# One flow of attention tiles across batches in a vision transformer layer: maxima in half tiles, the class key in columns, VectorE adding to the tokens

## Chip, cores and metric

One Trainium2 chip, one core. The metric is the device time of one execution in microseconds (us), as the median of several runs.

## What is computed

Four images (batches) of 1024 tokens of 64 numbers, and one class token each: a Fourier patch embedding, one attention with a cosine bias, and a mixture of eight experts of which each token takes two.

```python
h = _L0_tok_ref(x, L0_tok_W)                                   # (4, 1024, 64)
h = jnp.concatenate([jnp.broadcast_to(cls_tok, ...), h], axis=1)
h = h + _L0_attn_ref(_layernorm(h), Wq, bq, Wk, bk, Wv, bv, beta)
h = h + _L0_ffn_ref(_layernorm(h), Wg, bg, W1, b1, W2, b2)
...
Q, K, V = (x @ W.T + b for W, b in ...)
attn = einsum('bst', Q, K) / sqrt(d)
bias = sum_n beta[n] * cos(2 * pi * |s - t| / T_n)
scores = softmax(attn + bias)
out = einsum('bst,bte->bse', scores, V)
...
top_w, top_i = top_k(xf @ Wg + bg, 2); top_w = softmax(top_w)
out += w_dense[:, e] * (gelu(xf @ W1[e] + b1[e]) @ W2[e] + b2[e])   # for e in range(8)
```

## The kernel before

Five engines run queues of their own, written out by hand and tied by semaphores. The order of instructions in each queue is fixed, so an instruction that waits holds up all behind it.

**Set-up (0 to 96 us).** The images are loaded and embedded batch by batch; queries (QA, QB) and keys (KA, KB) are made as high and low fp16 parts. Beside it the scores' maxima of batch 0 are found.

**Attention (96 to 212 us).** Softmax subtracts the maximum of each query, which is a row of QA that joins in the score product, so all maxima of a batch must be there before its first score tile. A batch has 8 key tiles t of 128 keys by 1024 queries. For each, TensorE makes the scores (4 products of 512 columns, `scores`, L1331) into banks 0 and 1 or 2 and 3; ScalarE takes the exponential twice, once to fp16 (Phi, L561) and once to fp32 (P32, L566); GpSimd subtracts them (Plo, L1099); TensorE multiplies by the values (`values_high` L1345, 16 products of 65 columns; `values_low` L1352, 8) and adds up in banks 4 and 5. Scores run two tiles ahead.

**The next batch's maxima.** Beside this, TensorE makes the plain scores of the next batch in banks 6 and 7, half a query tile (512 keys) to a bank (`turn`, L1303), and VectorE reduces each half (L823). A bank is written again only after its reduction: `own` waits for it, in the queue of TensorE. `TURNS` says which turns stand in which tile: 0 and 1 are scores of the class key and maxima of the class query, 2 to 9 the tiles, 10 the row of maxima (L1311, after VectorE's last reduction), which ScalarE copies to QA (L553) before the next batch's first scores. Turn 11 is the class key's row of scores (L1320), ScalarE's exponential of it is Pc (L574), and `class_values` (L1360) adds its product with the class value, in fp32, at the end of the batch.

**End of a batch.** `normalise` divides by the sums (L850, L855) and so frees banks 4 and 5; GpSimd adds to the tokens (L1091). The second layernorm of a batch runs within the next one (L697, L699, L705, L710).

**The last batch** has no next one. In its place `LAST_SIDE` puts work of the experts beside the tiles: class scores and sums, T0 to T2 (transposed norms, L1398; ScalarE L592; VectorE L860), G0 (the gate of the first three batches: L1406, then VectorE L876 to L898).

**Experts (212 to 364 us).** For each batch 8 steps u of two hidden tiles (`hidden`, L1508 to L1511; gelu L638) and two output products (`outputs`, L1528). In the first batch `BEFORE` and `AFTER` put the rest of the preparation into the steps, before and after the outputs: T for norms, G1 the gate of the remaining tiles, W for transposed weights (L1412, copied by ScalarE L599), S for weights spread over partitions (L1538), "hidden" and "outputs" of the class token. Each first waits, in TensorE's queue, until the item before it has been taken out of banks 6 and 7 (`taken`): a W by ScalarE's copy, a T by VectorE's low part.

## Time and profile before

| | us |
|---|---|
| median of 3 runs | 370.71 |
| the runs | 370.76, 363.52, 370.71 |
| the profiled execution | 365.66 |
| its span, first to last instruction | 363.8 |
| mean granted TensorE clock in it | 0.948 |

The profiled execution lies between the fastest run and the other two. The span is 1.9 us less than its time; a change is summed against these.

### The profile page before, as it was taken

To read this page: it belongs to the slowest core of one execution; us is meant where nothing else is said; L and a number is where in the kernel's file an instruction comes from. 1 tells how busy PE (TensorE), PEld (TensorE's weight loads), DVE (VectorE), ACT (ScalarE), POOL (GpSimd) and SP (SyncE) were. 2 spreads that over 40 slices of the span, in tenths; PEclk is the share of its full clock that TensorE was granted. 3 is DMA by queue.
4 is the path that set the end of the run, shared out by engine and by line. 5 is a ranking of instruction groups with operands and counts; after the bars stand their busy time and mean duration, and the time that the engine had idled before them with its cause. 6 is when DMAs were issued, how large, how long until landed. Compare 5 with 4: busy or idle time off the path is not lost. (4 is left out here: it accounts for less than half of the span.)

```text
span 363.8 us, 6422 instructions
## 1 busy us (share of the span) xinstructions
PE 306.1 (84%) x2489; PEld 145.0 (40%) x2489; DVE 158.1 (43%) x254; ACT 206.3 (57%) x239; POOL 133.4 (37%) x85
## 2 busy tenths in 40 slices
PE   2499979947499979898976978987899999999995
PEld 2324414324246545645654832432333224223323
DVE  3352176661565088259358853164212212111213
ACT  1122716564767457648696447784565674676560
POOL 1002062274268268487696542020220340222031
PEclk9999989996789698989999989998999999999999
DMA  8999910000000000000000000000001001000101
GB/s 171 280 348 245 217 26 2 0 0 3 0 2 2 0 1 0 0 0 0 0 4 0 5 1 2 0 2 0 0 2 29 0 2 28 3 0 2 30 0 31
DMA packets 17718, 13.03 MB, mean 36 GB/s; under 512 B 7680, under 2 KB 17282, under 8 KB 17696
## 3 DMA queue, kind: packets, MB, share of 16 engines
q1 hardware_dynamic: 13092, 8.27, 10.1%
q10 hardware_dynamic: 4604, 4.45, 4.7%
q8 instruction: 16, 0.26, 0.3%
q14 instruction: 6, 0.05, 0.0%
HBM read 11.67 MB, written 1.05 MB: 35 GB/s over the span
## 5 line engine op out<-in xcount | busy, mean ns | idle before, releaser
L1099 POOL TENSOR_TENSOR xs<-xs 128x1024 f16<-128x1024 f32 x32 | 69.5, 2188 | 27.1 <-ACT xs L566 24.5
L1115 POOL TENSOR_TENSOR xs<-xs 128x1024 f32<-128x1024 f32 x11 | 26.0, 2364 | 106.5 <-DVE xs L996 106.5
L638 ACT ACTIVATE xs<-ps,b_sb 128x1024 f32<-128x1024 f32 x32 | 33.9, 1110 | 26.9 <-PE ps L1511 26.6
L561 ACT ACTIVATE xs<-ps 128x1024 f16<-128x1024 f32 x32 | 32.5, 1017 | 26.6 <-PE ps L1331 26.0
L996 DVE TENSOR_TENSOR xs<-ps,xs 128x512 f32<-128x512 f32 x30 | 19.3, 685 | 58.2 <-PE ps L1528 44.3
L1150 PE MATMUL ps<-xs,G 128*64 128x512 f32 x128 | 33.2, 644 | 5.3 <-DMA xs<-x_dram 5.3
L1508 PE MATMUL ps<-FA,WA 128*128 128x512 f16 x128 | 34.3, 389 | 2.7 <-ACT xs L638 2.7
L823 DVE TENSOR_REDUCE mpart<-ps 128x1 f32<-128x512 f32 x48 | 30.6, 684 | 10.3 <-PE ps L1303 9.9
L566 ACT ACTIVATE xs<-ps 128x1024 f32<-128x1024 f32 x32 | 32.5, 1015 | 0.0
L1528 PE MATMUL ps<-xs,w_sb 128*64 128x512 f32 x128 | 32.3, 628 | 0.0
L1331 PE MATMUL ps<-QA,KA 128*128 (+1 forms) x64 | 22.1, 431 | 6.7 <-ACT QA L553 6.7
L638 ACT ACTIVATE QA<-ps,b_sb 128x1024 f32<-128x1024 f32 x16 | 17.0, 1110 | 9.3 <-PE ps L1511 9.3
L1331 PE MATMUL ps<-QB,KB 128*128 (+1 forms) x64 | 22.0, 430 | 0.0
L1508 PEld LDWEIGHTS ps<-FA,WA 128*128 128x128 f16 x128 | 10.3, 99 | 28.7 <-issue 20.1
L1345 PE MATMUL ps<-Vh,xs 128*128 (+1 forms) x256 | 21.0, 197 | 0.5 <-DVE attn L855 0.2
L1303 PE MATMUL ps<-KA,QA 128*128 x48 | 17.1, 404 | 5.2 <-DVE mpart L823 4.9
L638 ACT ACTIVATE QB<-ps,b_sb 128x1024 f32<-128x1024 f32 x16 | 16.9, 1109 | 6.7 <-PE ps L1511 6.7
L1345 PE MATMUL ps<-Vl,xs 128*128 (+1 forms) x256 | 20.5, 197 | 0.0
L1511 PE MATMUL ps<-parts,WB 64*128 64x512 f16 x64 | 19.6, 387 | 0.0
L1510 PE MATMUL ps<-FA,WB 64*128 64x512 f16 x64 | 19.6, 387 | 0.0
L1345 PEld LDWEIGHTS ps<-Vh,xs 128*128 128x128 f16 x256 | 17.9, 100 | 2.2 <-issue 1.2
L1345 PEld LDWEIGHTS ps<-Vl,xs 128*128 128x128 f16 x256 | 17.5, 99 | 0.9 <-issue 0.6
(219 smaller groups left out, 554.2 us busy)
## 6 DMA issues: line engine op xcount, KB each, us to landing
xs<-x_dram SPq DMA_DIRECT2D x4, 1024.0 KB, 18.8
xs<-x_dram ACTq DMA_DIRECT2D x4, 1024.0 KB, 16.9
w1f<-w_dram SPq DMA_DIRECT2D x2, 512.0 KB, 16.6
out_dram<-h_tok SPq DMA_DIRECT2D x3, 256.0 KB
wf_sb<-wf_dram SPq DMA_DIRECT2D x1, 630.0 KB
KA<-ktab_dram SPq DMA_DIRECT2D x4, 128.0 KB, 10.2
w_sb<-w_dram SPq DMA_DIRECT2D x1, 512.0 KB, 18.0
out_dram<-h_tok SPq DMA_DIRECT2D x2, 128.0 KB
```

Of the source, the lines that this page charges most:

```text
L561: nc.scalar.activation(Phi[:, t % PART_RING, :], banks(2 * (t % 2), 2), ACT.Exp).then_inc(phi_done, 1)
L566: nc.scalar.activation(P32[:, t % P_RING, :], banks(2 * (t % 2), 2), ACT.Exp).then_inc(exp_done, 1)
L638: nc.scalar.activation(hid(x), banks(2 * (x % 2), 2), ACT.Gelu, bias=b1_sb[:, n:n + 1], scale=1.0 / WSCALE).then_inc(gelu_done, 1)
L823: nc.vector.tensor_reduce(mpart[:, i, k:k + 1], ps[:, 6 + k, :], AX_X, ALU.max).then_inc(side_free[k], 1)
L1099: nc.gpsimd.tensor_tensor(Plo[:, t % PART_RING, :], P32[:, t % P_RING, :], Phi[:, t % PART_RING, :], ALU.subtract).then_inc(plo_done, 1)
L1115: nc.gpsimd.tensor_tensor(esum, esum, eterm, ALU.add).then_inc(sum_ready, 1)
L1150: last = nc.tensor.matmul(ps[64 * h:64 * h + 64, b % 2, :], G[:, q, a, :], blocks_of(b)[:, a:a + NP, q, 32 * h:32 * h + 32], start=(i == 0 ...
L1331: last = nc.tensor.matmul(ps[:, pair + k, :], KX[:, cols(b, 128 * t, 128)], QX[:, cols(b, 512 * k, 512)], start=(g == 0), stop=(g == 1))
L1345: last = nc.tensor.matmul(sum_tile(i), Phi[:, t % PART_RING, 128 * i:128 * i + 128], VX[:, bass.ds(b * TILES + t, 1), :], start=(t == 0 an ...
L1508: nc.tensor.matmul(ps[:, 2 * o + k, :], WA[:, at[o]:at[o] + 128], FA[:, cols(bb, 512 * k, 512)], start=True, stop=False)
L1510: nc.tensor.matmul(ps[:, 2 * o, :], WB[0:64, at[o]:at[o] + 128], FA[0:64, cols(bb, 0, 512)], start=False, stop=True)
L1528: last = nc.tensor.matmul(ps[64 * o:64 * o + 64, 4 + k, :], w2_sb[:, tile_at(x), :], hid(x)[:, 512 * k:512 * k + 512], start=(u % 2 == 0), ...
```

## The change

- `attend` runs over all batches as one flow. The next batch's maxima are put as 16 single halves into tiles 0 to 5 (`HALVES`), its row of maxima into tile 6, its first scores into tiles 6 and 7. Of the halves of a tile, `halves[1:2]` is issued before the scores, `halves[0:1]` between their first and second pair of products, `halves[2:]` after them.
- The class key: the raw scores of 128 queries to it are a column (already made for the maxima, now of high and low parts); VectorE subtracts the maximum, ScalarE takes the exponential of 8 columns, and one product turns them (split in fp16) into 24 rows (`ckeyT`). `class_values` is then 8 fp16 products with 24 rows in tile 2. The 24-row values (`vsel`) are made once by GpSimd during the set-up. The two fp32 rows of turn 11, Pc, and the fp32 products go.
- The class queries' maxima (turn 1 and its like) go from each batch; one step "class rows" in the last batch finds all four.
- VectorE multiplies by the reciprocal and adds to the tokens in 8 instructions (one per tile of 64 columns); GpSimd's addition and the array `attn` go. The second layernorm moves to later places.
- T2 goes from the last batch to the first expert batch, and G0 covers two batches (16 tiles) instead of three; G1 has 17 instead of 9. W2 and W3 move one place back each.
- Loops over batches on TensorE, ScalarE, VectorE and GpSimd in the attention are written out.

```diff
-        USES = (12, 11)
+        USES = (11, 9)
...
-            return b * USES[bank] + n - 9
+            return b * USES[bank] + n - 8
...
-        GATE_PARTS = (slice(0, (B - 1) * TILES), slice((B - 1) * TILES, ALL))
+        CLASS_AT = 2
+        GATE_PARTS = (slice(0, 2 * TILES), slice(2 * TILES, ALL))
...
-        LAST_SIDE = ("class scores", "T0", "T1", "T2", "G0", "class sums")
...
-        BEFORE = {1: ("W0",), 2: ("S0",), 3: ("W2",), 4: ("S1",), 5: ("G1",), 6: ("S2",), 7: ("W4",)}
-        AFTER = {2: ("W1",), 3: ("T3",), 4: ("T4",), 5: ("hidden",), 6: ("W3",), 7: ("S3", "outputs")}
+        LAST_SIDE = ("class rows", "class scores", "T0", "T1", "class sums", "G0")
...
+        BEFORE = {1: ("W0",), 2: ("S0",), 3: ("T2",), 4: ("S1",), 5: ("G1",), 6: ("S2",), 7: ("W3", "W4")}
+        AFTER = {2: ("W1",), 3: ("T3",), 4: ("T4",), 5: ("hidden",), 6: ("W2",), 7: ("S3", "outputs")}
...
+            def class_key(b):
+                act.wait_ge(ckey_less, b + 1)
+                nc.scalar.activation(ckey[:, 1, :], ckey[:, 0, :], ACT.Exp).then_inc(ckey_exp, 1)
+            def class_key_rows(b):
+                act.wait_ge(side_full[0], side(b, 10, 0))
+                if b:
+                    act.wait_ge(hi_used, PART_RING + (b - 1) * TILES + CLASS_AT + 1)
+                nc.scalar.activation(ckeyT[:, :], ps[0:CROWS, 6, 0:128], ACT.Copy).then_inc(side_free[0], 1)
+            def exponentials(b):
...
                     if t == 0:
-                        act.wait_ge(lo_used, b * TILES + PART_RING)
-                        for k in range(2):
-                            act.wait_ge(side_full[k], side(b, 11, k))
-                            nc.scalar.activation(Pc[:, 512 * k:512 * k + 512], ps[0:1, 6 + k, :], ACT.Exp).then_inc(side_free[k], 1)
-                    if t == 2 and not (isinstance(b, int) and b == 0):
+                        class_key_rows(b)
+                    if t == TILES - 2 and b < B - 1:
+                        row_of_maxima(b + 1)
+                        class_key(b + 1)
+                    if t == TILES - 1 and 0 < b < B - 1:
                         square(N2 + b - 1, 128, TILES)
-                    if last and 1 <= t <= len(LAST_SIDE):
+                    if t == 3 and b == B - 1:
+                        square(N2 + b - 1, 128, TILES)
+                    if b == B - 1 and 1 <= t <= len(LAST_SIDE):
                         beside(LAST_SIDE[t - 1])
...
             act.sem_inc(exp_done, SCORE_RING)
             row_of_maxima(0)
+            class_key(0)
             take_transposed(B, SEQ)
-            exponentials(0, first=True)
-            row_of_maxima(1)
-            with act.Fori(1, B - 1) as b:
+            for b in range(B):
                 exponentials(b)
-                row_of_maxima(b + 1)
-            exponentials(B - 1, last=True)
             gate_exponentials(0)
...
                 else:
                     for k in range(2):
-                        dve.wait_ge(side_free[k], side(b, 9, k))
+                        dve.wait_ge(side_free[k], side(b, 8, k))
                 nc.vector.tensor_reduce(mneg[:, :], mpart[:, :, :], AX_X, ALU.max, negate=True).then_inc(m_ready, 1)
-                nc.vector.tensor_reduce(QA[64:65, bass.ds(CLS + b, 1)], mcls[:, 0:3], AX_X, ALU.max, negate=True).then_inc(mcls_ready, 1)
...
+                dve.wait_ge(m_ready, b + 1)
+                dve.wait_ge(ckey_exp, b)
+                nc.vector.tensor_tensor(ckey[:, 0, :], mpart[:, :, 2], mneg[:, :], ALU.add).then_inc(ckey_less, 1)
+            def split_class_key(b):
+                dve.wait_ge(ckey_exp, b + 1)
+                nc.vector.tensor_copy(ckey16[:, 0:2 * TILES].rearrange("p (r t) -> p r t", r=2),
+                                      ckey[:, 1, :].unsqueeze(1).broadcast_to([128, 2, TILES])).then_inc(ckey_hi, 1)
+                dve.wait_ge(ckey_hi, b + 1)
+                nc.vector.tensor_tensor(ckey16[:, 2 * TILES:CROWS], ckey[:, 1, :], ckey16[:, 0:TILES], ALU.subtract).then_inc(ckey_lo, 1)
...
+            def class_row_maxima():
+                dve.wait_ge(side_full[0], side(B - 1, 10, 0) + 1)
+                nc.vector.tensor_reduce(mcls[:, 0:2], ps[:, 6:8, :], AX_X, ALU.max).then_inc(rows_max, 1)
+                dve.wait_ge(rows_max, 1)
+                for b in range(B):
+                    nc.vector.tensor_reduce(QA[64:65, CLS + b:CLS + b + 1], mcls[32 * b:32 * b + 1, 0:3], AX_X, ALU.max,
+                                            negate=True).then_inc(mcls_ready, 1)
...
                 nc.vector.reciprocal(rden[:, :].rearrange("p (a i) -> p a i", a=2), sums[:, :, :, D]).then_inc(acc_recip, 1)
                 dve.wait_ge(acc_recip, b + 1)
-                dve.wait_ge(attn_added, b + 1)
-                r = rden[:, :].rearrange("p (a i) -> p a i", a=2).unsqueeze(3).broadcast_to([128, 2, 4, D])
-                nc.vector.tensor_tensor(attn[:, :, :].rearrange("p (a i) d -> p a i d", a=2), sums[:, :, :, 0:D], r, ALU.mult).then_inc(acc_free, 1)
+                for i in range(TILES):
+                    tokens = h_tok[:, b * TILES + i, :]
+                    last = nc.vector.scalar_tensor_tensor(tokens, sums[:, i // 4, i % 4, 0:D], rden[:, i:i + 1], tokens, ALU.mult, ALU.add)
+                last.then_inc(acc_free, 1)
...
+            split_class_key(0)
+            for b in range(B - 1):
+                class_key(b + 1)
+                if b == 2:
+                    tile_maxima(b + 1, 0, 2)
+                    second_scale(0)
+                    tile_maxima(b + 1, 2, TILES)
+                else:
+                    tile_maxima(b + 1, 0, TILES)
                 all_maxima(b + 1)
+                if b > 0:
+                    second_centre(b - 1)
+                split_class_key(b + 1)
+                if b > 0:
+                    norm_variance(N2 + b - 1, 128, TILES)
                 normalise(b)
-            c = B - 2
-            second_centre(c)
-            norm_variance(N2 + c, 128, TILES)
...
+            class_row_maxima()
+            second_scale(1)
+            second_centre(2)
...
+            dve.wait_ge(wcur_cleared, 1)
+            gate_ranks(0)
             normalise(B - 1)
...
+            second_scale(2)
...
...
+            nc.gpsimd.tensor_tensor(vsel[:, :, :], own_hi[:, :].unsqueeze(2).broadcast_to(by_tile),
+                                    vch[:, :].unsqueeze(1).broadcast_to(by_tile), ALU.mult).then_inc(vc_spread, 1)
...
-            def add_attention(b):
-                apart(pool)
-                pool.wait_ge(acc_free, b + 2)
-                tokens = h_tok[:, bass.ds(b * TILES, TILES), :]
-                nc.gpsimd.tensor_tensor(tokens, tokens, attn[:, :, :], ALU.add).then_inc(attn_added, 1)
...
             low_parts(0, 0, TILES)
-            add_attention(0)
-            with pool.Fori(1, B) as b:
-                low_parts(b, 0, 3)
-                rstd(N2 + b - 1, 128, TILES)
-                low_parts(b, 3, TILES)
-                add_attention(b)
+            low_parts(1, 0, TILES)
+            for b in range(2, B):
+                low_parts(b, 0, 1)
+                rstd(N2 + b - 2, 128, TILES)
+                low_parts(b, 1, TILES)
+            rstd(N2 + B - 2, 128, TILES)
...
+            def class_key_turn(b):
+                own(b, 0, 0)
+                class_key_scores(b, 6).then_inc(side_full[0], 1)
+            def tile_turn(b, h):
+                i, k = divmod(h, 2)
+                own(b, 1 + i, k)
+                nc.tensor.matmul(ps[:, 6 + k, :], QA[:, b * SEQ + 128 * i:b * SEQ + 128 * i + 128], KA[:, b * SEQ + 512 * k:b * SEQ + 512 * k + 512],
+                                 start=True, stop=True).then_inc(side_full[k], 1)
+            def row_turn(b):
+                pe.wait_ge(m_ready, b + 1)
+                for k in range(2):
+                    own(b, 9, k)
+                    bank = 6 + k if b else k
+                    for i in range(4):
+                        last = nc.tensor.matmul(ps[64:65, bank, 128 * i:128 * i + 128], mneg[:, 4 * k + i:4 * k + i + 1],
+                                                ident16[:, :], start=True, stop=True)
+                    last.then_inc(side_full[k], 1)
+            def class_key_row_turn(b):
+                pe.wait_ge(ckey_lo, b + 1)
+                own(b, 10, 0)
+                nc.tensor.matmul(ps[0:CROWS, 6, 0:128], ckey16[:, :], ident16[:, :], start=True, stop=True).then_inc(side_full[0], 1)
+            def scores(b, t, between=()):
                 pe.wait_ge(exp_done, b * TILES + t + 1)
@@ -1330,6 +1374,9 @@
                     for k in range(2):
                         last = nc.tensor.matmul(ps[:, pair + k, :], KX[:, cols(b, 128 * t, 128)], QX[:, cols(b, 512 * k, 512)],
                                                 start=(g == 0), stop=(g == 1))
+                    if g == 0:
+                        for h in between:
+                            tile_turn(b + 1, h)
                 last.then_inc(score_done, 1)
...
             def class_values(b):
+                pe.wait_ge(side_free[0], side(b, 10, 0))
+                pe.wait_ge(vc_ready, 1)
+                for i in range(TILES):
+                    nc.tensor.matmul(sum_tile(i), ckeyT[:, :], vsel[:, i, :], start=False, stop=False, skip_group_check=True)
+            def first_scores(b):
                 for k in range(2):
-                    pe.wait_ge(side_free[k], side(b, 11, k))
-                for i in range(TILES):
-                    nc.tensor.matmul(sum_tile(i), Pc[:, 128 * i:128 * i + 128], Vc[:, :],
-                                     start=False, stop=False, skip_group_check=True)
-            def first_scores(b):
-                for k in range(2):
-                    pe.wait_ge(side_free[k], side(b, 10, k))
+                    pe.wait_ge(side_free[k], side(b, 9, k))
                 scores(b, 0)
-                scores(b, 1)
...
+            def attend(b):
+                more = b < B - 1
                 for t in range(TILES):
-                    turns = TURNS[t] if more else []
-                    for n in turns[0:-1]:
-                        turn(b + 1, n)
+                    halves = HALVES[t] if more else ()
+                    if t == 0:
+                        class_key_row_turn(b)
+                        if more:
+                            class_key_turn(b + 1)
+                        scores(b, 2, halves[0:1])
+                        halves = halves[1:]
+                    if more and t == TILES - 2:
+                        row_turn(b + 1)
                     values_high(b, t)
-                    for n in turns[-1:]:
-                        turn(b + 1, n)
+                    if t == CLASS_AT:
+                        class_values(b)
+                    for h in halves[1:2]:
+                        tile_turn(b + 1, h)
                     if not more and t < len(LAST_SIDE):
                         beside(LAST_SIDE[t])
-                    if t + 2 < TILES:
-                        scores(b, t + 2)
+                    if 0 < t < TILES - 2:
+                        scores(b, t + 2, halves[0:1])
+                    elif t == 0:
+                        for h in halves[0:1]:
+                            tile_turn(b + 1, h)
+                    elif more and t == TILES - 2:
+                        first_scores(b + 1)
+                    for h in halves[2:]:
+                        tile_turn(b + 1, h)
                     if t > 0:
                         values_low(b, t - 1)
-                class_values(b)
                 if more:
-                    first_scores(b + 1)
+                    scores(b + 1, 1)
                 values_low(b, TILES - 1)
...
+            def class_rows():
+                pe.wait_ge(side_free[0], side(B - 1, 10, 0))
+                pe.wait_ge(side_free[1], side(B - 1, 9, 1))
+                for b in range(B):
+                    for k in range(2):
+                        last = nc.tensor.matmul(ps[32 * b:32 * b + 1, 6 + k, :], QA[:, CLS + b:CLS + b + 1], KA[:, b * SEQ + 512 * k:b * SEQ + 512 * k + 512],
+                                                start=True, stop=True)
+                last.then_inc(side_full[0], 1)
...
+            HALVES = ((0, 1), (2, 3, 4), (5, 6, 7), (8, 9, 10), (11, 12, 13), (14, 15), (), ())
...
-            with pe.Fori(0, B - 1) as b:
-                attend(b, True)
-            attend(B - 1, False)
+            for b in range(B):
+                attend(b)
```

## Rows read from the trace of the kernel before

**Rows 1.** The page: busy time of the engines, share of the span, instructions.

```profile
PE 306.1 (84%) x2489; PEld 145.0 (40%) x2489; DVE 158.1 (43%) x254; ACT 206.3 (57%) x239; POOL 133.4 (37%) x85
```

**Rows 2.** Timeline of ScalarE: start, length, engine, line, operation, idle before.

```profile
96.96 0.59 ACT L574 ACTIVATE Pc<-ps 1x512 f32<-1x512 f32 x1 [1.76 <-PE ps L1320]
...
98.24 1.00 ACT L561 ACTIVATE xs<-ps 128x1024 f16<-128x1024 f32 x1
...
117.62 1.07 ACT L553 ACTIVATE QA<-ps 1x512 f16<-1x512 f32 x2 [1.05 <-PE ps L1311]
122.64 1.02 ACT L561 ACTIVATE xs<-ps 128x1024 f16<-128x1024 f32 x1 [3.95 <-PE ps L1331]
...
152.14 1.02 ACT L561 ACTIVATE xs<-ps 128x1024 f16<-128x1024 f32 x1 [2.29 <-PE ps L1331]
...
180.21 1.02 ACT L561 ACTIVATE xs<-ps 128x1024 f16<-128x1024 f32 x1 [2.29 <-PE ps L1331]
...
207.84 1.02 ACT L566 ACTIVATE xs<-ps 128x1024 f32<-128x1024 f32 x1
```

**Rows 3.** Timeline of TensorE in batch 0, same columns.

```profile
107.47 0.61 PE L1303 MATMUL ps<-KA,QA 128*128 x2
108.63 0.39 PE L1303 MATMUL ps<-KA,QA 128*128 x1
...
113.14 0.59 PE L1303 MATMUL ps<-KA,QA 128*128 x2
...
115.15 0.59 PE L1303 MATMUL ps<-KA,QA 128*128 x2
...
117.20 0.61 PE L1311 MATMUL ps<-ident,mneg 128*1 128x128 f16 x8 [0.67 <-DVE mneg L833]
```

**Rows 4.** Timeline of VectorE in the same stretch.

```profile
107.89 2.48 DVE L823 TENSOR_REDUCE mpart<-ps 128x1 f32<-128x512 f32 x4 [0.25 <-PE ps L1303]
```

**Rows 5.** Timeline of TensorE, end of batch 0.

```profile
118.08 2.70 PE L1360 MATMUL ps<-Vc,Pc 1*128 1x65 f32 x16
```

**Rows 6.** Timeline of VectorE: the division, and the nearest small instruction.

```profile
181.56 0.69 DVE L855 TENSOR_TENSOR attn<-ps,rden 128x512 f32<-128x512 f32 x1
...
210.02 0.27 DVE L948 SCALAR_TENSOR_TENSOR h_tok<-ps,rcls,h_tok 4x64 f32<-4x64 f32 x1
```

**Rows 7.** Lines L1423, L1435: count, ns min/median/max, first and last start in us.

```profile
L1423 PE MATMUL ps<-QA,KA x32: 163/163/164, 183.2 to 184.8; 128*128 128x1 f16 x32
...
L1435 PE MATMUL ps<-Vh,Pzh x32: 192/196/197, 202.6 to 205.5; 128*4 128x65 f16 x32
```

**Rows 8.** Stretches: from:to, length, TensorE busy (instructions), granted clock, DMA share, GB/s.

```profile
122.00:126.00 4.00, 4.00 (x18) 0.50 0.00 0
...
249.00:254.00 5.00, 5.00 (x20) 0.67 0.00 0
```

**Rows 9.** Timeline of ScalarE in the first expert batch.

```profile
232.78 1.01 ACT L599 ACTIVATE w1f<-ps 64x1024 f16<-64x1024 f32 x1
...
255.05 2.12 ACT L638 ACTIVATE xs<-ps,b_sb 128x1024 f32<-128x1024 f32 x2
```

**Rows 10.** Timeline of TensorE and VectorE in the first expert batch.

```profile
233.84 1.06 PE L1398 MATMUL ps<-ic,xs 128*64 128x128 f32 x8
...
235.99 1.22 DVE L860 TENSOR_TENSOR FA<-ps,FA 64x1024 f16<-64x1024 f32 x1 [6.24 <-ACT FA L592]
...
248.71 0.90 PE L1538 MATMUL ps<-w1f,sel_sb 128*128 128x512 f16 x2 [2.41 <-DVE hcls L973]
...
255.38 1.94 PE L1528 MATMUL ps<-QA,w_sb 128*64 128x512 f32 x8
```

**Rows 11.** Timeline of VectorE: steps of the gate with 24 tiles and with 9.

```profile
202.65 1.76 DVE L881 TENSOR_TENSOR xs<-logits 128x1536 f32<-128x1536 f32 x1
...
242.16 0.23 DVE L876 SCALAR_TENSOR_TENSOR logits<-ps,bg_sb 128x72 f32<-128x72 f32 x1 [0.70 <-PE ps L1406]
...
243.71 0.76 DVE L881 TENSOR_TENSOR xs<-logits 128x576 f32<-128x576 f32 x1
```

More of the change, by code:

```diff
@@ L937, in _ @@
             norm_low(0)
-            second_scale(c)
-            for c in range(1, B - 1):
-                norm_low(c)
-            dve.wait_ge(wcur_cleared, 1)
-            gate_ranks(0)
+            norm_variance(N2 + 2, 128, TILES)
+            norm_low(1)
             mine = h_tok[0:B, B * TILES, :]
@@ L1457, in taken @@
                 n = int(what[1]) if what[1].isdigit() else 0
-                pe.wait_ge(*{"class scores": (cq_exp, 3), "class sums": (cq_added, 1), "hidden": (hcls_biased, 1), "T": (f_lo, n + 1),
+                pe.wait_ge(*{"class rows": (mcls_ready, B), "class scores": (cq_exp, 3), "class sums": (cq_added, 1), "hidden": (hcls_biased, 1), "T": (f_lo, n + 1),
                              "G": (gate_step, GATE_STEPS * n + 1), "W": (wT_copied, n + 1), "S": (spread_copied, n + 1)}[what if len(what) > 2 else what[0]])
@@ L1467, in beside @@
                 held[0] = what
-                {"class scores": class_scores, "class sums": class_sums, "hidden": class_hidden, "outputs": class_outputs,
+                {"class rows": class_rows, "class scores": class_scores, "class sums": class_sums, "hidden": class_hidden, "outputs": class_outputs,
                  "T": lambda: transposed_norm(int(what[1])), "G": lambda: gate(int(what[1])), "W": lambda: transposed_weights(int(what[1])),
                  "S": lambda: spread_weights(0, int(what[1]))}[what if len(what) > 2 else what[0]]()
-            TURNS = [[0, 1], [2, 3], [4], [5, 6], [7], [8], [9], [10]]
+            HALVES = ((0, 1), (2, 3, 4), (5, 6, 7), (8, 9, 10), (11, 12, 13), (14, 15), (), ())
             pe.sem_inc(hi_used, PART_RING)
@@ L1475, in _ @@
             pe.wait_ge(parts_copied, B)
-            turn(0, 10)
+            row_turn(0)
             pe.wait_ge(k_lo, 2)
-            for k in range(2):
-                pe.wait_ge(side_free[k], side(0, 10, k))
-            scores(0, 0)
+            first_scores(0)
             transposed(B, TILES, 128)
```

223 lines of the change are left out of this document (96 added, 127 removed).

## The prediction

> **What bounds the kernel now.** I read the page first: TensorE is busy 84% of the span, ScalarE 57%, VectorE 43%, GpSimd 37% [rows 1]. That average hides the attention, so I read ScalarE's timeline next, since each tile of 128 keys ends in two exponentials. The first exponential of batches 1, 2 and 3 starts at 122.64, 152.14 and 180.21, and the last exponential ends at 207.84 + 1.02 = 208.86 [rows 2]. A batch thus takes 29.5, 28.07 and 28.65 us, while its 16 exponentials of about 1.0 us need some 16.
>
> Two things fill the rest. Between batches ScalarE copies the row of maxima and then waits 3.95 us for the first scores [rows 2]; in that gap stands the fp32 product of the class key, 2.70 us [rows 5]. And within a batch TensorE is the bound where one turn stands in a tile: turns follow each other at 113.14 and 115.15, 2.01 us [rows 3]. Two products of 512 columns show 0.59 to 0.61 against 0.39 for one, so one takes about 0.215 us. Six of them are 1.29, and the other 0.72 are the value products: by their counts 0.48 for `values_high`, 0.24 for `values_low`.
>
> Where two turns stand in a tile, the banks decide. The pair of halves issued at 107.47 is reduced from 107.89, the bank is written again at 108.63 [rows 3], and four reductions take 2.48 with 0.68 for one, that is one each 0.60 [rows 4]. So: 0.42 from issue to the start of the reduction, 0.60 for each reduction in VectorE's queue, 0.14 back to TensorE.
>
> **Part 1: the tiles with three halves.** Tiles 1 to 4 issue halves in the order second, first, third: (3, 2, 4), (6, 5, 7), (9, 8, 10), (12, 11, 13). Even halves use bank 6, odd ones bank 7, and VectorE reduces in the order of the numbers. This closes a loop. Half 5 is issued between the two pairs of scores; VectorE can start on it 0.42 later, then reduces 5, 6 and 7 (1.80); half 9 needs the bank of 7, released 0.14 later; then half 9 itself (0.215) and the first pair of scores (0.43), and half 8 is issued. Sum 0.42 + 1.80 + 0.14 + 0.645 = 3.0 us per tile. TensorE's own path is shorter: half 7 must wait for half 5 (1.16), then 0.215, `values_low` 0.24, `values_high` 0.48, half 9 and two products 0.645, sum 2.74. I take 3.0.
>
> **Part 2: the boundary.** Let z be the end of the last exponential of a batch. Then, on ScalarE, the squares of the layernorm (0.55, as between two instructions of 512 columns) and two exponentials (1.95) to z + 2.5. On TensorE the scores of tile 1, the last low products, the class key's row, the 16 products of the class key's column (32 of the like start in 183.2 to 184.8 together with 32 others, so 0.025 each, 0.4 us [rows 7]) and one pair of scores: the first half goes at about z + 3.8. VectorE's `normalise` starts at z + 2.5 (GpSimd's 2.1 and 0.3 of products): the division was 0.69 [rows 6]. Now it is 8 instructions. The nearest row, 4 partitions by 64 columns, shows 0.27; the lower bound is 0.69 / 8 = 0.09. I take 0.2, so 1.6 + 0.2 for the reciprocal, ending at z + 4.3, while the products that need banks 4 and 5 come at z + 4.7: it costs nothing. At 0.27 it would end at z + 4.9 and cost 0.2 a batch. What hides it is the wait for the class key's copy; GpSimd's addition, off the path, goes for nothing.
>
> The Trainium skill, page VectorE: DVE Perf Modes, section on the TRN2 errata, gives a fixed cost per instruction, 120 cycles plus one per column from PSUM, and warns of many small tiles; by it an instruction is (120 + 64) / 0.96 GHz = 0.19 us, an estimate that agrees with what I take.
>
> Half 2 goes at z + 6.75, then 5, 8 and 11 each 3.0 later, half 14 at 18.75; the last reductions, the negation (0.2) and the row of maxima follow at z + 20.8. From the row's products to its copy 117.20 to 117.62, copies 1.07 [rows 2, 3], the exponential of the class key 0.15: z + 22.45, then tile 7's two exponentials: z' = z + 24.4. ScalarE's queue is in order, so tile 7's exponentials stand behind the row. The boundary as such shrinks from over 5 us to 2.5, but the wait moves ahead of tile 7.
>
> Batch 1: 24.4 instead of 29.5, -5.1. Batch 2: the same, and `second_scale(0)` (1.05, as that step takes in batch 2 of the trace) stands between reductions: 25.4 instead of 28.07, -2.7. Batch 0: the exponential of tile 1 starts at 98.24 after the two of Pc, the first of which waits to 96.96 [rows 2]; now it can start at 96.4. TensorE is at half clock there; I get tile 2 at 99.6, half 2 at 102.5, half 14 at 114.5, z at 120.2, so batch 1 starts at 120.2 instead of 122.64, -2.4. These three carry the removed fp32 product and the removed turns 1 and 11 too; they are not counted again.
>
> **Part 3: the last batch.** "class rows" is 8 products of 0.215 (1.7), then a reduction of 1024 columns (1.2) and four small ones (0.6) before TensorE may go on with the class scores (1.65 [rows 7]); the exponential of tile 3 comes 10.4 after that of tile 0, against 9.1 in the trace. Then T0, T1 (each waits for ScalarE's copy 1.0 and VectorE's low part 1.25), the class sums (2.9 for 96 products [rows 7]) and G0: tiles 4 to 7 at 13.9, 17.3, 22.8, 25.3, the end at 27.2. T2's slot, 4.4, is gone. -1.45. VectorE's gate of 16 tiles ends 0.5 us after the sums are ready, about as before.
>
> The Trainium skill, page TensorE: Matmul & The Clock Gate, Part 3, says that products with outputs at different multiples of 32 partitions run together; by it the class rows take some 0.5 us and the sum would be 1.3 lower. No row here shows it.
>
> **Part 4: the first expert batch.** TensorE's queue is the chain here; each wait adds. (a) T2 stands where W2 stood. T3 starts at 233.84, right after ScalarE's copy of W2 (232.78 to 233.79) [rows 9, 10]. T2 is only taken by VectorE's low part, 1.22 more [rows 10]: +1.3. (b) G1 has 17 tiles. VectorE's chain from 242.16 to the class token's bias is what TensorE waits for at 248.71, 2.41 exposed [rows 10, 11]. A large step goes from 0.76 (9 tiles) by 1.00 per 15 tiles [rows 11] to 1.29: four of them +2.1; about ten small ones +0.07: +0.7; the gate's own products 16 x 0.025 = +0.4. Sum +3.2, all exposed. (c) W3 and W4 are back to back at step 7. ScalarE does two gelus from 255.05 to 257.17 first, then copies W3 (1.0): W4 can start at 258.15, and the outputs at 258.4 instead of 255.38 [rows 9, 10]: +3.0. Together +7.5. (d) After the 2.41 us wait the clock fell to 0.67 on average over 5 us [rows 8]; with longer waits I add one more such stretch: 5 x 0.33 = +1.6, taken 1.5.
>
> **Set-up.** Two row products and a 1.2 us reduction go; GpSimd's six small instructions lie in its idle time before 48 us. Bounds 0 and -1; I take 0, since a wait for the keys' low part bounds that stretch.
>
> **Sum.** -2.4 - 5.1 - 2.7 - 1.45 + 7.5 + 1.5 = -2.6 us on 365.66: 363. The median shown is 5 above the profiled execution; with it the same sum gives 368. I write 365, between them. About 2% is what a measurement of this kernel can tell from no change.
>
> **Rivals.**
> (A) Faster: the halves don't hold TensorE. If VectorE has always drained before, a tile with three halves costs 2.01 + 0.215 = 2.2, which is 0.8 less in 4 tiles of 3 batches: -9.6, to 355. For it: single turns cost 2.01 without a wait [rows 3]. Against: a bank needs 1.16 from issue to release, and each such tile uses one twice. Chance 0.24.
> (B) Faster: the waits of part 4 are covered, because the steps ahead end later or gelus come earlier; -7 gives 357. Against: the 2.41 us in the row. 0.08.
> (C) Slower, one mechanism: the clock. At 122 to 126 TensorE ran at 0.50 after a lull [rows 8]. In the new flow it waits in every tile. At half clock the own work of a tile with three halves, 2.01 + 0.215 = 2.2, becomes 4.4, 1.4 over the 3.0. If half of the 12 such tiles fall under it, +8.4, and 2 to 3 more in the expert batch: 374 to 376. It decides from about six tiles on. 0.14.
> The Trainium skill, page TensorE: Matmul & The Clock Gate, Part 1, says that the clock follows recent activity; the row above agrees.
> (D) The change doesn't do what it says: the 24-row product, or the flow, costs another wait that keeps the old boundary: within 2% of before. 0.04.
>
> **How the numbers follow.** My forecast has 0.50, and alone spans 357 to 371 (bounds: set-up -1, class rows -1.3, clock 0 to +4, handshake 2.74 to 3.2 per tile: -3 to +2.4). The range 352 to 374 takes in A and B and part of C. Faster by over 2%: A 0.20, B 0.05, the forecast's tail 0.06, sum 0.31. Slower by over 2%: C 0.10 and 0.02 of the forecast. Within 2%: 0.57.
>
> **What would show it.** Right: in tiles 3 to 6 of batches 0 to 2 the exponentials start 3.0 apart, with TensorE idle until VectorE's reductions; the first exponentials of batches 1 to 3 at about 120, 144.6 and 170; waits of T3, of the class token's hidden step (over 5 us) and of W4. Wrong: spacings of 2.2; a first expert batch no longer than before; a granted clock at half for tens of us.

## The result, and the profile after

| | before | after |
|---|---|---|
| median of the runs, us | 369.07 (363.52 to 370.76) | 376.32 (375.43 to 377.39) |
| profiled execution, us | 365.66 | 375.43 |
| its span, us | 363.8 | 373.6 |

The ratio after to before is 1.031 (95% interval 1.0253 to 1.0367): slower by 3.1%, where 365 us, no change, was forecast and the range ended at 374. Over all its sets of runs the kernel before spreads over 10 us (360.44 to 370.91), and a ratio leaves out its slow runs, those more than 1.5% above its fastest (here 370.71 and 370.76), so this one is to some 365 us and not to the median of 369.07. Each ratio below is to runs of the kernel before on the same chip in the same set.

The page of the changed kernel first, busy time of the engines. TensorE is busy 6.4 us less than in [rows 1] in a span 9.8 us longer: it idles for 73.9 us instead of 57.7.

```profile
PE 299.7 (80%) x2477; PEld 138.8 (37%) x2477; DVE 155.8 (42%) x285; ACT 204.1 (55%) x239; POOL 134.8 (36%) x87
```

ScalarE's timeline of the changed kernel answers to [rows 2].

```profile
106.96 1.02 ACT L590 ACTIVATE xs<-ps 128x1024 f16<-128x1024 f32 x1 [1.29 <-PE ps L1375]
...
109.98 1.02 ACT L590 ACTIVATE xs<-ps 128x1024 f16<-128x1024 f32 x1 [1.08 <-PE ps L1375]
...
113.00 1.02 ACT L590 ACTIVATE xs<-ps 128x1024 f16<-128x1024 f32 x1 [1.08 <-PE ps L1375]
...
117.64 1.07 ACT L570 ACTIVATE QA<-ps 1x512 f16<-1x512 f32 x2 [2.70 <-PE ps L1358]
...
120.79 1.03 ACT L590 ACTIVATE xs<-ps 128x1024 f16<-128x1024 f32 x1
...
203.91 1.02 ACT L595 ACTIVATE xs<-ps 128x1024 f32<-128x1024 f32 x1
...
271.17 2.12 ACT L665 ACTIVATE xs<-ps,b_sb 128x1024 f32<-128x1024 f32 x2 [4.87 <-PE ps L1574]
```

Tiles with three halves are 3.02 apart, the first pair of them in a batch 3.23 (103.73 to 106.96). The first exponentials of batches 1, 2 and 3 start at 120.79, 148.18 and 175.43: periods of 27.39 and 27.25. The last exponential ends at 204.93, 3.9 sooner than before. The other cut I use is the first gelu of the second pair of batch 1, at 271.17, against 262.41 before. What lies between is the **expert stretch**: 53.55 before, 66.24 after, +12.7. What comes behind it grows by 1.0 (101.4 to 102.4), at the very end: up to 87.5 us behind the cut the gelus of both profiles agree within 0.02 us, and from 365 on the granted clock was 0.69, where before it was 1.00 from 351 to the end. So -3.9 + 12.7 + 1.0 = +9.8, the difference of the spans. Attention gave too little, the first expert batch took too much.

TensorE in the changed kernel: halves 0 and 2 of batch 1, which the sum further down goes by, the class rows, then the waits up to and in the expert stretch.

```profile
125.62 0.39 PE L1348 MATMUL ps<-KA,QA 128*128 128x512 f16 x1 [0.52 <-DVE mpart L835]
...
129.76 0.38 PE L1348 MATMUL ps<-KA,QA 128*128 128x512 f16 x1
...
180.34 0.61 PE L1481 MATMUL ps<-KA,QA 128*1 128x512 f16 x8
...
208.19 0.62 PE L1399 MATMUL ps<-Vh,xs 128*128 128x65 f16 x8 [2.97 <-POOL xs L1148]
...
216.51 0.59 PE L1571 MATMUL ps<-FA,WA 128*128 128x512 f16 x2 [2.10 <-ACT xs L665]
...
234.05 1.06 PE L1457 MATMUL ps<-ic,xs 128*64 128x128 f32 x8 [1.29 <-DVE FA L895]
...
251.54 1.03 PE L1601 MATMUL ps<-w1f,sel_sb 128*128 128x512 f16 x2 [4.64 <-DVE hcls L1013]
252.51 3.49 PE L1591 MATMUL ps<-xs,w_sb 128*64 128x512 f32 x8
...
261.29 0.30 PE L1471 MATMUL ps<-ic,xs 128*64 128x128 f32 x1 [1.90 <-ACT w1f L629]
261.51 2.76 PE L1591 MATMUL ps<-QA,w_sb 128*64 128x512 f32 x8
```

The waits for T2, the gate and W4 are the ones forecast. Two others were not, 2.97 and 2.10. The first of them costs little: in the kernel before, TensorE had the fp32 product of the class key to do there and then waited 1.00.

```profile
208.84 1.99 PE L1360 MATMUL ps<-Vc,Pc 1*128 1x65 f32 x16
211.83 0.62 PE L1352 MATMUL ps<-Vh,xs 128*128 128x65 f16 x8 [1.00 <-POOL xs L1099]
```

From the end of the last exponential to these low products it was 2.97 us before and is 3.26 now. The wait of 2.10 is new. And behind waits the same eight products of 512 columns take 3.49 and 2.76 us; at full clock they took 1.94 [rows 10]. Stretches of TensorE in the changed kernel, columns as in [rows 8]:

```profile
126.00:130.00 4.00, 4.00 (x41) 0.58 0.03 6
...
206.00:211.00 5.00, 2.81 (x16) 0.69 0.00 0
...
218.00:223.00 5.00, 5.00 (x22) 0.66 0.00 0
...
251.50:256.00 4.50, 4.46 (x11) 0.54 0.00 0
...
264.00:270.00 6.00, 4.89 (x40) 0.56 0.00 0
```

VectorE in batches 1 and 2 of the changed kernel:

```profile
123.86 1.62 DVE L882 SCALAR_TENSOR_TENSOR h_tok<-ps,rden,h_tok 128x64 f32<-128x64 f32 x8
125.41 0.15 DVE L835 COPY mpart<-ps 128x8 f32<-128x8 f32 x1
...
139.44 1.89 DVE L841 TENSOR_REDUCE mpart<-ps 128x1 f32<-128x512 f32 x3 [1.13 <-PE ps L1348]
...
157.09 1.84 DVE L737 TENSOR_TENSOR xs<-centred,stats 128x512 f32<-128x512 f32 x1
```

The eight adds cost 1.62, 0.20 each as taken. The copy of the class-key column stands behind them, and the first half waits for it.

Behind the last batch, the reciprocal of `normalise` comes at once behind the gate's steps, where in the kernel before VectorE was done with them and waited 2.20 us for the sums. First the kernel before, then the changed one:

```profile
212.49 0.21 DVE L850 RECIPROCAL rden<-ps 128x8 f32<-128x8 f32 x1 [2.20 <-PE ps L1352]
```

```profile
209.25 1.22 DVE L920 SCALAR_TENSOR_TENSOR xs<-xs 128x1024 f32<-128x1024 f32 x1
210.50 0.21 DVE L878 RECIPROCAL rden<-ps 128x8 f32<-128x8 f32 x1
```

### The profile page after: what moved, and what is told of

The parts are those of the page before. It is cut to its first block and busy times, and to the rows that moved or that the text cites. A ratio compares the mean times of both kernels' runs of the same rounds, so it can differ in the third digit from the quotient of the medians.

```text
span 373.6 us, 6048 instructions
## 1 busy us (share of the span) xinstructions
PE 299.7 (80%) x2477; PEld 138.8 (37%) x2477; DVE 155.8 (42%) x285; ACT 204.1 (55%) x239; POOL 134.8 (36%) x87
## 3 DMA queue, kind: packets, MB, share of 16 engines
HBM read 11.68 MB, written 1.05 MB: 34 GB/s over the span
## 5 line engine op out<-in xcount | busy, mean ns | idle before, releaser
L1375 PE MATMUL ps<-QA,KA 128*128 128x512 f16 x64 | 21.1, 415 | 8.4 <-ACT QA L570 7.2
L1348 PE MATMUL ps<-KA,QA 128*128 128x512 f16 x48 | 19.4, 405 | 7.8 <-DVE mpart L841 6.0
L1392 PE MATMUL ps<-Vh,xs 128*128 128x65 f16 x256 | 21.9, 202 | 1.1 <-DVE h_tok L882 0.9
L1392 PE MATMUL ps<-Vl,xs 128*128 128x65 f16 x256 | 21.7, 201 | 0.0
L1375 PE MATMUL ps<-QB,KB 128*128 128x512 f16 x64 | 21.0, 414 | 0.0
L1392 PEld LDWEIGHTS ps<-Vh,xs 128*128 128x128 f16 x256 | 18.7, 103 | 3.3 <-ACT xs L590 2.1
L1392 PEld LDWEIGHTS ps<-Vl,xs 128*128 128x128 f16 x256 | 18.7, 103 | 1.3 <-issue 1.1
```

The source lines that it names most:

```text
L1375: last = nc.tensor.matmul(ps[:, pair + k, :], KX[:, cols(b, 128 * t, 128)], QX[:, cols(b, 512 * k, 512)], start=(g == 0), stop=(g == 1))
L1392: last = nc.tensor.matmul(sum_tile(i), Phi[:, t % PART_RING, 128 * i:128 * i + 128], VX[:, bass.ds(b * TILES + t, 1), :], start=(t == 0 an ...
```

## The experiments

Edits are to the changed kernel unless said otherwise. The expectations call experiment 3 "the third kernel". The experiments were run in three sets (1 to 4, 5 to 8, 9 to 11), and the changed kernel itself (376.32) in an earlier one. From set to set the mean of the kernel before that the ratios go by lay between 361.8 and some 365 us, so a difference of two times from different sets is good to about 3 us; differences of spans and of stretches in the profiles are given beside them.

**1. The order of the halves.** The loop of 3.0 us per tile comes from issuing halves as second, first, third while VectorE reduces them by number. Here they are issued by number.

```
-                    for h in halves[1:2]:
+                    for h in halves[0:1] if t > 0 else ():
                         tile_turn(b + 1, h)
...
-                        scores(b, t + 2, halves[0:1])
+                        scores(b, t + 2, halves[1:2])
```

> The changed kernel with the halves of a tile issued in the order of their numbers: the first before the scores, the second between the pairs, the third after. If the bank loop sets the pace (TensorE waits for three reductions in each such tile), tiles 3 to 6 of a batch go from 3.02 us apart to 2.2 to 2.4, a batch loses some 2.5 to 3 us, all three 8, and the time is about 368 where the changed kernel has 376. If the clock or ScalarE's order sets the pace, the spacing stays near 3.0 and the time near 376.

Measured: 362.49 us (361.46 to 363.33), ratio 1.0018 (0.9954 to 1.0081). The whole loss against the kernel before is gone. ScalarE's timeline of this kernel:

```profile
107.63 1.02 ACT L590 ACTIVATE xs<-ps 128x1024 f16<-128x1024 f32 x1 [0.76 <-PE ps L1375]
...
109.87 1.02 ACT L590 ACTIVATE xs<-ps 128x1024 f16<-128x1024 f32 x1 [0.31 <-PE ps L1375]
...
112.10 1.02 ACT L590 ACTIVATE xs<-ps 128x1024 f16<-128x1024 f32 x1 [0.29 <-PE ps L1375]
...
115.37 1.07 ACT L570 ACTIVATE QA<-ps 1x512 f16<-1x512 f32 x2 [1.33 <-PE ps L1358]
```

Tiles with three halves are 2.24 apart, the 2.2 that rival A priced, and batches 1 to 3 begin at 118.52, 140.81 and 164.48: periods of 22.3 and 23.7. The bank loop is shown, and so is that the order alone makes it. The time is 13.8 us less and the span 13.3. In batches 0 and 1 the three intervals between tiles with three halves shrink by 0.53, 0.78 and 0.79, and the row of maxima, which waits 1.33 instead of 2.70, gains another 1.37: 3.5 a batch. Batch 2 is 3.6 shorter, so this is 10.5 of the 13.3. The rest isn't the loop: in the first tiles of batch 1 the granted clock was 1.00 at 124 to 128, where the changed kernel had 0.58 at 126 to 130 (1.6), the expert stretch is 64.6 instead of 66.24, the last 0.7 lie in the last batch and the end, and the set-up is 1.2 longer.

**2. The last items as before.** T2 beside the last batch, the gate in 24 and 9 tiles, W2 to W4 where they were, VectorE's and GpSimd's order with them.

```
-GATE_PARTS = (slice(0, 2 * TILES), slice(2 * TILES, ALL))
-LAST_SIDE = ("class rows", "class scores", "T0", "T1", "class sums", "G0")
-... 3: ("T2",), ... 7: ("W3", "W4")   /   6: ("W2",), 7: ("S3", "outputs")
+GATE_PARTS = (slice(0, 3 * TILES), slice(3 * TILES, ALL))
+LAST_SIDE = ("class rows", "class scores", "T0", "T1", "T2", "G0", "class sums")
+... 3: ("W2",), ... 7: ("W4",)        /   6: ("W3",), 7: ("S3", "outputs")
```

> The changed kernel with the side work placed as before: T2 and the gate of 24 tiles in the last attention batch, 9 tiles in the second gate, W2, W3 and W4 one place later. If the work moved into the first expert batch is what made the change slower, the time from the end of the last exponential to the gelus of the second batch falls from 66.2 us by 10 to 12 (back to about 54), the last attention batch grows by 3 to 4 for T2, and the total falls by 6 to 9, to 367 to 370. If that stretch is longer only through the clock of these runs, the waits go but the total stays within 2 us of 376.

Measured: 365.42 us (365.24 to 365.68), ratio 1.01 (1.0046 to 1.0155). The expert stretch is 57.0 instead of 66.24; the span is 9.9 less. The 3.4 us that are left over the kernel before lie ahead of T3, where ScalarE's square makes TensorE wait 4.02. The last batch takes 29.4 with T2 and took 29.5 without it, where 3 to 4 us more were expected.

**3. Both.**

> Both edits together. If they are separate costs on one chain, their gains add: 8 and 7, about 361, 1 to 2 per cent below the kernel before. If they are the same cost seen twice, it gains no more than the better of them.

Measured: 352.98 us (351.46 to 353.64), ratio 0.975 (0.9685 to 0.9815): faster than both kernels. The gains nearly add: -13.8 and -10.9 us from 376.32, together -23.3 (in the spans 13.3, 9.9 and 22.4). One wait stays, and this is ScalarE, then TensorE, of this kernel:

```profile
202.85 0.69 ACT L473 ACTIVATE squares<-centred 128x576 f32<-128x576 f32 x1 [3.10 <-DVE centred L726]
```

```profile
204.68 1.95 PE L1575 MATMUL ps<-FA,WA 128*128 128x512 f16 x4 [3.73 <-ACT xs L665]
```

**4. The kernel before with the new places of the last items.** The mirror image of experiment 2.

> The kernel before with only the side work placed as in the changed kernel (T2 in the first expert batch, gates of 16 and 17 tiles, W2 to W4 moved). If this placement is the cost, the first expert batch grows by 9 to 12 us and the last attention batch falls by 4 (T2's place): 5 to 8 us slower than before, 372 to 376 on a base near 367. If the placement costs only in company with the new flow, it is within 2 us of before.

Measured: 369.79 us (369.32 to 370.39), ratio 1.0222 (1.0163 to 1.028). The expert stretch is 61.96, +8.4 over before. The last batch took 28.8, no less than the 28.65 with T2, where a fall of 4 was expected. Its attention is the old code, and ScalarE's timeline shows what that takes when the clock holds (its granted clock at 118 to 126 was 1.00):

```profile
121.45 1.02 ACT L561 ACTIVATE xs<-ps 128x1024 f16<-128x1024 f32 x1 [2.40 <-PE ps L1330]
...
148.28 1.02 ACT L561 ACTIVATE xs<-ps 128x1024 f16<-128x1024 f32 x1 [2.29 <-PE ps L1330]
...
175.11 1.02 ACT L561 ACTIVATE xs<-ps 128x1024 f16<-128x1024 f32 x1 [2.29 <-PE ps L1330]
```

26.83 twice, not the 29.5 and 28.07 of [rows 2], which held the fall of [rows 8]. The same code in experiment 11's profile gives 26.84 and 26.82. So against the old code undisturbed, the changed kernel's 27.39 and 27.25 are no gain at all. In experiment 11's profile the old attention ends its last exponential at 204.69; the changed kernel ends it at 204.93.

What TensorE did before the fall doesn't tell the two apart. Stretches of experiment 4, then of the kernel before:

```profile
112.00:118.00 6.00, 5.33 (x93) 1.00 0.01 3
118.00:122.00 4.00, 4.00 (x35) 1.00 0.00 0
```

```profile
112.00:118.00 6.00, 5.33 (x99) 1.00 0.01 3
118.00:122.00 4.00, 4.00 (x26) 0.65 0.00 0
```

**5. The square behind the gelus.** Experiment 3, with the gate's weights of batch 0 ahead of the last normalisation on VectorE, and ScalarE's square moved past two steps.

```
+            gate_weights(0)
             normalise(B - 1)
...
-            square(N2 + B - 1, 128, TILES + 1)
             experts(0, first=True)
...
+                    if first and u == 1:
+                        square(N2 + B - 1, 128, TILES + 1)
```

> The third kernel of the first set (halves in number order, T2 and the gate where they were, W2 to W4 as before; 352.98 us) with ScalarE's square of the last 384-column set moved from ahead of the first two gelus to behind them, and the gate's weights of batch 0 ahead of the last batch's normalisation on VectorE. In that kernel the square waited 3.10 us for VectorE's centring and the hidden layer's product behind it waited 3.73 us, with half a clock after it. If that wait stretches the expert part, it goes, and the time is 349 to 352 us. The rival is that the next items (W0, the expert outputs) then wait for the same centring a step later: 352 to 354 us.

Measured: 347.91 us (346.21 to 349.0), ratio 0.9557 (0.9474 to 0.964), the fastest kernel here. Its expert stretch is 51.8 (experiment 3: 56.75), its span 345.0 (351.2). ScalarE's timeline and the stretches of TensorE of this kernel:

```profile
205.46 0.68 ACT L473 ACTIVATE squares<-centred 128x576 f32<-128x576 f32 x1 [0.86 <-DVE centred L727]
```

```profile
196.00:210.00 14.00, 10.69 (x54) 1.00 0.01 1
210.00:245.00 35.00, 29.24 (x220) 1.00 0.00 0
```

A full clock all through, where experiment 3 had 0.52 at 204 to 210. TensorE waits 1.08 at that place instead of 3.73. That is 2.65 of the 4.9 gained in the stretch; the rest goes to products at full instead of half clock.

**6. Products that do nothing, in the wait of 4.64 us.**

```
+            def keep_running(n):
+                for i in range(n):
+                    nc.tensor.matmul(ps[:, 7, :], WA[:, 0:128], FA[:, 0:512], start=True, stop=True)
...
+                if what == "S2":
+                    keep_running(20)
```

> The changed kernel with 20 extra products of 512 columns into a bank that nothing else uses, in the 4.6 us in which TensorE waits for the S2 item of the first expert batch. Throwaway work is added, nothing is left out. If the granted clock after that wait is a cost of its own (S2, the outputs and S3 ran at a clock of 0.54 after it), the outputs fall from 2.76 to about 1.95 us and the time from 376.3 to 372 to 374 us. The rival, that the stretch goes by what is waited for and not by the clock, gives 376 us or, if the extra products outlast the wait, 377 to 379 us.

Measured: 372.37 us (371.32 to 373.47), ratio 1.0229 (1.0149 to 1.031). TensorE in this kernel, from the extra products on:

```profile
247.51 4.49 PE L1512 MATMUL ps<-FA,WA 128*128 128x512 f16 x20
252.21 0.61 PE L1607 MATMUL ps<-w1f,sel_sb 128*128 128x512 f16 x2 [0.21 <-DVE hcls L1013]
252.74 1.94 PE L1597 MATMUL ps<-xs,w_sb 128*64 128x512 f32 x8
...
261.00 1.94 PE L1597 MATMUL ps<-QA,w_sb 128*64 128x512 f32 x8
...
264.65 1.95 PE L1522 MATMUL ps<-w_sb,hcls 128*4 128x64 f32 x32
```

The same waited-for thing comes no sooner, yet the products behind it take 1.94 instead of 3.49 and 2.76, the class outputs 1.95 instead of 3.32. The stretch is 62.4 (66.24): 3.8 us of it were the clock. W4 still waits 1.90 here, and the clock behind it stays at 1.00, so that wait alone doesn't bring the second fall (264 to 270 in the changed kernel). The profile decides here; the intervals of the two ratios overlap.

**7. W4 one place later.**

```
-        BEFORE = {... 7: ("W3", "W4")}     AFTER = {... 7: ("S3", "outputs")}
+        BEFORE = {... 7: ("W3",)}          AFTER = {... 7: ("W4", "S3", "outputs")}
```

> The changed kernel with W4 moved from directly behind W3 to behind the expert outputs' predecessor, one item later. W4 waited 1.90 us in the changed kernel. If back to back placement costs what was forecast (3.0 us for both, half of it or more here), the time falls by 1.5 to 3 us to 373 to 375 us. The rival is that the wait only moves to the next item that needs VectorE: 376 us, no change.

Measured: 370.54 us (369.5 to 371.22), ratio 1.018 (1.0103 to 1.0257), more than either view expected. The stretch is 61.6, -4.6: the wait of 1.90 goes, and the second outputs take 1.94 and the class outputs 1.95, at full clock. The first outputs, behind a wait of 4.63, still take 3.10. So filling the first wait (experiment 6) and removing the second each prevent the second fall; gains from the two waits don't add.

**8. The adds on GpSimd again.** Experiment 3 with one multiply of 128x512 on VectorE and the sum with the tokens on GpSimd.

> The third kernel of the first set (352.98 us) with the normalisation as it was before the change: one multiply of all eight heads on VectorE, then the add to the tokens on GpSimd, behind its low part of the next batch's first half. If VectorE's eight adds to the tokens (about 0.2 us each, 1.6 us) hold up the first half of scores, the first half comes 0.9 us sooner in each batch: 350 us. The rivals: no change (353 us), since GpSimd's chain ends later than VectorE's anyway, or 354 to 356 us, since GpSimd's add of about 1.3 us then stands in the queue ahead of its later parts.

Measured: 352.89 us (352.0 to 354.68), ratio 0.9694 (0.9613 to 0.9775), as experiment 3. VectorE's copy came 1.07 behind the reciprocal instead of 1.78, and batch 1 took 21.6 instead of 22.3. Batch 2 gave it back (24.5 instead of 23.7): there `second_scale` took 2.61 us and the granted clock was 0.63 at 151 to 155. In the total, who adds doesn't matter.

**9. The class key's copy ahead of the adds.** Experiment 5, `class_key(b + 2)` called between the reciprocal and the eight adds.

> The late-square kernel (347.91 us) with VectorE's copy of the next batch's class-key column (0.15 us) moved from behind the eight adds to the tokens (1.62 us) to between the reciprocal and the adds, for batches 2 and 3. In every batch the first half's product on TensorE waited for that copy (0.5 us), and the row's exponentials for the half. If the adds ahead of the copy hold up the first half, it comes some 0.5 to 1.6 us sooner in two batches and the time is 345 to 347 us. The rival is that the maxima only come sooner where ScalarE's exponentials or TensorE's clock set the pace: 348 us, no change.

Measured: 348.84 us (346.84 to 349.68), ratio 0.9632 (0.9572 to 0.9693): no change. The first half of batch 2 was 0.3 us sooner behind the reciprocal (144.74 from 143.05, against 145.93 from 143.92), with a granted clock of 0.83 instead of 1.00 at 140 to 146. But VectorE's first reduction of a half began 2.75 us behind the reciprocal instead of 2.43, since the eight adds now stand between the copy and it. So the edit moved the wait and didn't remove it; the rival's number came true, its reason isn't shown.

**10. T2 and the gate alone as before.** W2 to W4 stay as the change has them.

> The changed kernel (376.32 us) with T2 and the gate's parts of 24 and 9 tiles back as they were, and W2 to W4 left as the change has them. All of the last items put back gave 365.42 us, W4 alone one item later gave 370.54 us. By the prediction's items T2 with its wait costs 1.3 us and the 17-tile gate 3.2 us: 371 to 372 us. The rival is that with W3 and W4 still back to back and the clock still falling there, a large part of the 10.9 us stays: 373 to 375 us. If more than half goes, 368 to 370 us, the clock's falls belong to the gate and not to the weights' items.

Measured: 369.61 us (367.68 to 370.45), ratio 1.018 (1.0114 to 1.0245): -6.7 us from 376.32, where the prediction's items come to 4.5. The stretch is 59.8, -6.4. It still waits 4.00 for ScalarE's square. With the 5.8 us of experiment 7 this is 12.5, more than the 10.9 of all items together.

**11. The late square in the kernel before.** The edits of experiment 5.

> The kernel before (some 365 us) with the same two edits that gained 5 us in the third kernel: the gate's weights of batch 0 ahead of the last normalisation on VectorE, and ScalarE's square of the last set behind the gelus of the next step instead of ahead of them. In the kernel before the square waited less than 1 us. If the 5 us belong to the wait that the change made, nothing is gained here: 365 us, within 2 us. The rival is that the same edits help any version: 360 to 362 us.

Measured: 366.2 us (361.5 to 369.47), ratio 1.0133 (1.0053 to 1.0214): no gain, if anything a small loss. The stretch is 53.6, as before. The 5 us belong to a wait that the new flow makes, not to any version.

## Why the prediction was wrong

Each part of the sum against the same profile of the kernel before, in us:

| | forecast | measured | off by |
|---|---|---|---|
| batch 0 | -2.4 | -1.85 | +0.55 |
| batch 1 | -5.1 | -2.1 | +3.0 |
| batch 2 | -2.7 | -0.8 | +1.9 |
| last batch | -1.45 | +0.85 | +2.3 |
| expert stretch | +9.0 | +12.7 | +3.7 |
| behind it | 0 | +1.0 | +1.0 |
| sum | -2.6 | +9.8 | +12.4 |

**Part 1, right.** 3.02 us per tile against 3.0, by the loop as drawn; experiment 1 breaks it and gets 2.24.

**Part 2, the first failed step: the batch period.** I forecast 24.4 for batch 1; it was 27.39. From the last exponential's end (120.89) the first half went 4.73 later, not 3.8 (+0.9: GpSimd's low part, 1.17 of wait for it, then the copy behind the adds, where I had said that `normalise` costs nothing). From there to half 2 it was 4.14, not 2.95 (+1.2: clock 0.58 at 126 to 130). The four loops to half 14 took 12.28, not 12.0 (+0.3; the first 3.23, the others 3.02), and from the row's products (144.09) to the next batch's first exponential 4.1, not 3.6 (+0.5). Sum +2.9 of the 3.0. In batch 2 `second_scale(0)` took 1.84, not 1.05 (+0.8), and the period was 27.25, not 25.4; the other 1.0 I haven't split up. Batch 0 was right within 0.6 (120.79 against 120.2).

What made the miss dangerous was the base. The saving looked like 5.1 and 2.7 because [rows 2] come from an execution in which the clock had fallen at 118 to 126. By experiment 4 the old code needs 26.83. A sum against one execution inherits that execution's accidents, and here it hid that the changed flow had only 2.4 and 1.4 us to gain in these batches (26.83 less 24.4 and 25.4), less than the error of my model. Nor was there a lull ahead of that fall, as rival C has it: TensorE was busy for 5.33 of the 6 us up to 118, as in experiment 4, and all of 118 to 122, where the clock was already 0.65. So this row doesn't show that the clock follows activity; the 0.67 of [rows 8] behind a wait of 2.41, and experiment 6, do.

**Part 3, failed too: T2's slot.** The last batch took 29.5, not 27.2. The excess is there by tile 4, whose exponential starts 16.2 us behind that of tile 0 instead of 13.9, with a granted clock of 0.67 at 181 to 190. I had counted 4.4 us for the slot of T2. In 8 profiles with T2 in it the last batch takes 27.4 to 29.4, in 5 without 28.5 to 29.5, and experiments 2 and 4, which put T2 in and out, change it by 0.15 at most: nothing of the 4.4 shows. How much of that is the clock, which fell differently in each, was not separated. The class rows took 0.61 us for eight products, where I took 1.7. The Trainium skill, page TensorE: Matmul & The Clock Gate, Part 3, was right: outputs on different multiples of 32 partitions run together. The 1.1 us that this gave were outweighed.

**Part 4, the second failed step: the clock and one wait.** The waits that I named came: T3 1.29 (1.3), the hidden step 4.64 (I had said over 5), a large gate step 1.29 (1.29), W4 1.90. Yet the stretch grew by 12.7, not 9.0. Up to T3 it grew by 4.1, where I had 1.3; from T3 to S2 by 2.6 (3.2); from S2 to the end by 5.9 (3.0, and 1.5 for the clock).

The 2.8 ahead of T3 come of a sentence of part 3: VectorE's gate of 16 tiles was to end 0.5 us after the sums are ready, "about as before". It ended 1.7 after them; before, VectorE had waited 2.20 for them. The gate's first step on VectorE, which came 7.7 us ahead of the end of the last exponential, now comes 2.7 ahead of it. So `normalise` and the centring come later, ScalarE's square waits 1.46 for them and TensorE 2.10, and behind that the clock was 0.66 at 218 to 223 (1.00 at the same place before). The fall at 206 to 211 isn't new: the four products behind it take 1.90 us in both kernels. In the kernel of experiment 3 the same wait was 3.73, and experiment 5 gains 4.9 by taking the square away from there.

The 1.5 for the clock behind S2 was the other short term: experiment 6 shows 3.8, which leaves 2.1 for W3 and W4. The experiments price the items with their clock: T2 and the gate 6.7 (forecast 4.5), W3 and W4 5.8 (3.0), both 10.9 (7.5 and 1.5 of clock).

**The rivals.** C, the clock, had the right end (374 to 376) and partly the right cause: a half clock behind waits, but in the first tiles of batch 1, in the last batch and in the expert batch, not in half of the tiles with three halves. A failed as a forecast but was the version one edit away. B did not happen: every wait of part 4 showed.

**What stays open.** Why the clock of the kernel before falls at 118 to 126 in some executions and not in others, and which of the two edits of experiment 5 gained more, since they were not run apart. Nor was it tried which part of the change makes the 22 to 24 us periods of the ordered version: half tiles, the class key in columns, or the free fp32 slot.

Why `second_scale` of one shape took from 0.69 to 2.61 us can be read from the traces. In experiment 3 GpSimd begins nothing until 0.09 us after it, and it takes 0.69; in experiment 8 GpSimd had begun a low part just before:

```profile
182.50 0.69 DVE L737 TENSOR_TENSOR xs<-centred,stats 128x512 f32<-128x512 f32 x1 [0.35 <-POOL stats L1090]
```

```profile
148.10 2.61 DVE L739 TENSOR_TENSOR xs<-centred,stats 128x512 f32<-128x512 f32 x1
```

```profile
148.03 4.66 POOL L1158 TENSOR_TENSOR xs<-xs 128x1024 f16<-128x1024 f32 x2
```

GpSimd's line holds two low parts; the first (2.13) ends at 150.16 and VectorE's instruction at 150.71. The 0.83, 1.84 and 1.96 of experiment 5, the changed kernel and experiment 9 also start within a low part and end 0.5 to 0.6 us after it. No run was made to test this.

## What to carry to other kernels

When work is cut into smaller tiles over two banks, issue it in the order in which the consumer drains it; one swap cost up to 0.8 us a tile and 3.5 us a batch, and without it the whole loss was gone. Price a moved item with the clock behind its wait: a wait of 4.64 us on TensorE cost 3.8 more in what followed. Ask which engine a moved item makes late for its next duty: the gate's steps made VectorE late for the last normalisation. And before counting a saving against a trace, check the granted clock in the stretch that is to be saved.

## What the runs showed of the hardware

Twenty products of throwaway work made a kernel 3.8 us shorter in the stretch behind them, by keeping the granted clock at 1.00 where it had been 0.54. Eight products of 128x512 with one-row outputs in different groups of 32 partitions took 0.61 us together, where two plain ones show 0.59 to 0.61 [rows 3]. VectorE's small instructions of 128x64 from the banks took 0.20 us each, near 0.19, the estimate worked out from the fixed cost that the Trainium skill's page VectorE: DVE Perf Modes, section on the TRN2 errata, gives. VectorE's multiply in `second_scale` (128x512, nothing of it in the banks) took 0.69 us with GpSimd idle at its start and 2.61 when it started 0.07 us after an instruction of GpSimd of 2.13.
